# Causal mask as rows of the key and query stacks, with the maxima and the convolution placed anew

## What was changed

- The mask becomes 26 further rows of both stacks (`marks`): the products of query marks and key marks are 0 where a key is allowed and hugely negative where not. Rows 96 to 98 of the queries are zero during the maxima; a DMA from `padding` zeroes them before each reload. GpSimd makes the marks once at the start, a DMA shifts them to partition 96, and ScalarE copies them into the four stacks. The mask matmuls go; the scores of a head are now five matmuls with 755 columns, where before five had 1,126. The DMAs that wrote ones go too.
- The second bank of `mx` is reduced by one instruction into three columns, two of which one small minimum joins before the maxima are split (`nm_joined`).
- In steps with X and M the heads 5, 8 and 13 score no maxima; the last three are scored at the end of the step, between the transposes and the projection out. The first half of the maxima is split at head 10 (before 8) and transposed at head 14 (before 10).
- A convolution tile is done in two pieces of 3 and 2 taps over heads 0 and 1, 2 and 3, 5 and 6 (before whole in heads 2, 3, 4). The transposes of n1 move from heads 6 to 8 to 7 to 9. In steps without X the convolution comes in heads 1 to 3.
- Routing and the residues of q and k lie elsewhere on VectorE, and `WORK` is ordered to match: logits and top at head 8 (6 and 7), index 9 (8), one-hot 10 (9), chosen 11 (10), weights 12 (11), and positions stay at 13; residues 11, 12 and 15 (10, 11 and 14). The transposes of n2 go to heads 3 and 6 (2 and 3), the gate's logits to 7 (5).

```diff
@@ -27,6 +27,16 @@
 LOADS = sum(copies for copies, _, _ in Q_RUNS) + len(K_RUNS)
 SROWS = HS * len(Q_PART)
 XROWS = SROWS + PARTS
+FIVE = 5
+MARKS = -(-128 // FIVE)
+MROWS = XROWS + MARKS
+assert MROWS <= 128
+QUERY_MARKS = [2.0 ** (72 - 26 * i) for i in range(FIVE)]
+KEY_MARKS = [-2.0 ** (26 * i - 52) for i in range(FIVE)]
 E, HID, TOPK = 16, 128, 4
...
+MAXIMA_AT = [0, 1, 2, 3, 4, 6, 7, 9, 10, 11, 12, 14, 15]
+CONV_AT = [0, 2, 5]
 F32 = mybir.dt.float32
...
@@ -80,12 +94,12 @@
-WORK = ([("tb", 0, "T"), ("mt", 1, "E"), ("tb", 1, "T"), ("conv", 0, "F"), ("rt", 0, "R"), ("conv", 1, "F"), ("rt", 1, "R"), ("tb", 2, "T"),
-         ("conv", 2, "F"), ("onorm", 0, "E"), ("lg", 0, "R")] + [("n1t", t, "F") for t in range(NT)]
-        + [("onorm", 1, "E"), ("qk", 0, "F"), ("mt", 0, "M"), ("qk", 1, "F"), ("rk", 0, "R"), ("onorm", 2, "E"), ("qk", 2, "F"), ("qk", 3, "F"),
-           ("onorm", 3, "E"), ("v", 0, "F"), ("ot", 0, "E"), ("ot", 1, "E")] + [("out", t, "E") for t in range(NT)] + [("v", 1, "F"), ("v", 2, "F")])
-FIRST_WORK = ([("conv", t, "F") for t in range(NT)] + [("n1t", t, "F") for t in range(NT)] + [("qk", u, "F") for u in range(3)]
-              + [("mt", 0, "M"), ("qk", 3, "F")] + [("v", t, "F") for t in range(NT)])
+WORK = ([("tb", 0, "T"), ("conv", 0, "F"), ("mt", 1, "E"), ("tb", 1, "T"), ("conv", 1, "F"), ("rt", 0, "R"), ("tb", 2, "T"),
+         ("onorm", 0, "E"), ("conv", 2, "F"), ("rt", 1, "R"), ("n1t", 0, "F"), ("lg", 0, "R"), ("n1t", 1, "F"), ("n1t", 2, "F"),
+         ("onorm", 1, "E"), ("qk", 0, "F"), ("qk", 1, "F"), ("rk", 0, "R"), ("onorm", 2, "E"), ("mt", 0, "M"), ("qk", 2, "F"), ("qk", 3, "F"),
+         ("onorm", 3, "E"), ("v", 0, "F"), ("ot", 0, "E"), ("ot", 1, "E")] + [("out", t, "E") for t in range(NT)] + [("v", 1, "F"), ("v", 2, "F")])
+FIRST_WORK = ([("conv", t, "F") for t in range(NT)] + [("n1t", t, "F") for t in range(NT)] + [("qk", u, "F") for u in range(2)]
+              + [("mt", 0, "M"), ("qk", 2, "F"), ("qk", 3, "F")] + [("v", t, "F") for t in range(NT)])
 PER_BATCH = {"conv": NT, "n1t": NT, "qk": 4, "v": NT, "onorm": GROUPS, "ot": KC, "mt": 2, "out": NT,
              "rt": KC, "lg": 1, "rk": 1, "tb": 3}
 AHEAD = {"F": 2, "M": 1, "E": 0, "R": -1, "T": 1 - B}
...
                         wait_apart(sp, parts_ready, 4 * f + 2 * half + 2)
-                        wait_apart(sp, stack_in[half], 16 * LOADS * f)
+                        wait_apart(sp, stack_in[half], stacked(f - 1))
                         sp.dma_start(qk_scratch[half].rearrange("q a p t -> p q a t"),
                                      qkp[:, :, :, half, :]).then_inc(qk_stored[half], 16)
                         if X:
                             wait_apart(sp, ex_ready, H * s + (half + 1) * HH)
                         wait_apart(sp, qk_stored[half], 16 * (f + 1))
+                        if X:
+                            sp.dma_start(Qs[p][SROWS:XROWS, half * HH:(half + 1) * HH, :],
+                                         padding[0:PARTS, 0:TP // 2].bitcast(BF16).unsqueeze(1).to_broadcast([PARTS, HH, TP])
+                                         ).then_inc(stack_in[half], 16)
                         for copies, part, row in Q_RUNS:
                             for c in range(copies):
...
@@ -578,28 +604,26 @@
                 def maxima_scores(m, h):
                     if h % HH == 0:
-                        pe.wait_ge(stack_in[h // HH], 16 * LOADS * (m + 1))
+                        pe.wait_ge(stack_in[h // HH], stacked(m))
+                    if h == 0 and m < 2:
+                        pe.wait_ge(marks_ready, 2 * (m + 1))
                     q, k = Qs[m % 2], Ks[m % 2]
                     wait(pe, mxa_done, H * m + h)
-                    pe.matmul(mx[:, 0, 256:T], ident_bf[:], mask_bf[:, 0, 0:T - 256], start=True, stop=False, skip_group_check=True)
-                    pe.matmul(mx[:, 0, 0:T], q[0:SROWS, h, 256:TP], k[0:SROWS, h, 0:T], start=False, stop=True,
-                              skip_group_check=True).then_inc(mxa_ready, 1)
+                    pe.matmul(mx[:, 0, 0:256], q[0:SROWS, h, 256:TP], k[0:SROWS, h, 0:256], start=True, stop=True)
+                    pe.matmul(mx[:, 0, 256:T], q[:, h, 256:TP], k[:, h, 256:T], start=True, stop=True).then_inc(mxa_ready, 1)
                     wait(pe, mxb_done, H * m + h)
-                    pe.matmul(mx[:, 1, :].rearrange("p (a c) -> p a c", a=2)[:, :, 0:128], ident_bf[:], mask_bf[:], start=True, stop=False, skip_group_check=True)
-                    pe.matmul(mx[:, 1, 0:128], q[0:SROWS, h, 0:128], k[0:SROWS, h, 0:128], start=False, stop=False, skip_group_check=True)
-                    pe.matmul(mx[:, 1, 128:384], q[0:SROWS, h, 128:256], k[0:SROWS, h, 0:256], start=False, stop=True,
-                              skip_group_check=True).then_inc(mxb_ready, 1)
+                    pe.matmul(mx[:, 1, 0:128], q[:, h, 0:128], k[:, h, 0:128], start=True, stop=True)
+                    pe.matmul(mx[:, 1, 128:256], q[0:SROWS, h, 128:256], k[0:SROWS, h, 0:128], start=True, stop=True)
+                    pe.matmul(mx[:, 1, 256:384], q[:, h, 128:256], k[:, h, 128:256], start=True, stop=True).then_inc(mxb_ready, 1)
                 def exp_scores(h):
                     if h % HH == 0:
                         pe.wait_ge(nmax_in[h // HH], 16 * PARTS * (s + 1))
-                    if h == 0:
-                        pe.wait_ge(ones_in, 16 * 2 * PARTS)
                     q, k = Qs[p], Ks[p]
                     wait(pe, exp_done, H * s + h)
-                    pe.matmul(ex[:, 0, 0:T], k[:, h, 0:128], q[:, h, 0:T], start=True, stop=True)
-                    pe.matmul(ex[:, 1, 0:T - 128], k[:, h, 128:256], q[:, h, 128:T], start=True, stop=True)
-                    pe.matmul(ex[:, 1, T - 128:T], k[:, h, 256:TP], q[:, h, 256:TP], start=True, stop=True).then_inc(ex_ready, 1)
+                    pe.matmul(ex[:, 0, 0:T], k[0:XROWS, h, 0:128], q[0:XROWS, h, 0:T], start=True, stop=True)
+                    pe.matmul(ex[:, 1, 0:T - 128], k[0:XROWS, h, 128:256], q[0:XROWS, h, 128:T], start=True, stop=True)
+                    pe.matmul(ex[:, 1, T - 128:T], k[0:XROWS, h, 256:TP], q[0:XROWS, h, 256:TP], start=True, stop=True).then_inc(ex_ready, 1)
...
@@ -622,14 +646,15 @@
                         mm = pe.transpose(w[:, 128 * t:128 * (t + 1)], oT_raw[:, g % 2, 128 * t:128 * (t + 1)], ident[:])
                     mm.then_inc(rawt_ready, 1)
-                def conv(t):
-                    w = bank("conv", t)
-                    if t == 0:
+                def conv(t, first, last):
+                    w = bank("conv", t) if first == 0 else work[:, plan(s, "conv", t)[0], :]
+                    if t == 0 and first == 0:
                         pe.wait_ge(x_in, 16 * (f + 1))
-                    for c in range(CONTEXT):
+                    for c in range(first, last):
                         mm = pe.matmul(w[0:ROWS[t], 0:D], xT[:, 128 * t + c:128 * t + c + ROWS[t]], convw[:, c, :],
                                        start=(c == 0), stop=(c == CONTEXT - 1))
-                    mm.then_inc(conv_ready, 1)
+                    if last == CONTEXT:
+                        mm.then_inc(conv_ready, 1)
...
@@ -698,38 +723,42 @@
                         slots_table(h // 2, 0)
                     if X:
                         exp_scores(h)
-                        if M:
-                            maxima_scores(m, h)
+                        if M and h in MAXIMA_AT:
+                            maxima_scores(m, MAXIMA_AT.index(h))
                     elif M and h >= FIRST_MAXIMA:
                         maxima_scores(m, h - FIRST_MAXIMA)
+                    if F and not X and 1 <= h < 4:
+                        conv(h - 1, 0, CONTEXT)
+                    if F and X and h - 1 in CONV_AT:
+                        conv(CONV_AT.index(h - 1), 3, CONTEXT)
+                    if F and X and h in CONV_AT and h != 5:
+                        conv(CONV_AT.index(h), 0, 3)
                     if X and h == 1:
                         transpose_maxima(s, 1)
-                    if F and 2 <= h < 5:
-                        conv(h - 2)
-                    if R and 2 <= h < 2 + KC:
-                        transpose_n2(s, p, h - 2)
+                    if R and h in (3, 6):
+                        transpose_n2(s, p, h // 3 - 1)
                     if X and h == 5:
                         transpose_raw(0)
-                    if R and h == 5:
+                        if F:
+                            conv(2, 0, 3)
+                    if F and (7 if X else 6) <= h < (10 if X else 9):
+                        transpose_n1(h - (7 if X else 6))
+                    if R and h == 7:
                         gate_logits(s)
-                    if F and 6 <= h < 9:
-                        transpose_n1(h - 6)
                     if X and h == 9:
                         transpose_raw(1)
                     if F and h in (10, 11):
                         project_qk(h - 10)
```

(151 more changed lines are left out.)

16 lines of the change are left out of this document (8 added, 8 removed).

## What the kernel has to compute

```python
h = relu(conv5(x) @ W + b); h = gamma * (h - mean) * rsqrt(var + eps) + beta
qkv = layernorm(h) @ attn_W + attn_b                  # 16 heads, q, k, v of 16
scores = where(key <= query, k . q / 4, -10000)
h = h + (softmax(scores over keys) @ v) @ out_W + out_b
n = layernorm(h); top 4 of 16 by softmax(n @ gate_w.T), weights renormalised
h = h + sum_k weight_k * w2_k(silu(w1_k n) * w3_k n) + shared expert
```

## Where the time went without the edit

| | before |
|---|---|
| time, median of 3 | 724.25 us (722.38 to 724.37) |
| the profiled execution | 724.96 us, span 723.2 us |
| PE, PEld busy | 601.4 us (83%), 434.0 us (60%) |
| DVE, POOL, ACT busy | 512.8 us (71%), 413.2 us (57%), 275.4 us (38%) |
| one exponential of a head (ACT, 128x742) | 787 ns |
| maximum of 371 columns, of 256 columns (DVE) | 538 ns, 414 ns |
| PE clock, share of full | 0.936 |

### One profiled run, no edit

The page is one execution under the profiler, slowest core; times in us unless marked ns, Lnnn a source line. Parts: engine busy times, 40 slices in busy tenths (PEclk is TensorE's granted clock), DMA queues, the critical chain, the costliest instruction groups (busy, mean ns, idle before and its releaser), DMA issues.

```text
span 723.2 us, 14242 instructions
## 1 busy us (share of the span) xinstructions
PE 601.4 (83%) x4020; PEld 434.0 (60%) x4020; DVE 512.8 (71%) x1844; ACT 275.4 (38%) x601; POOL 413.2 (57%) x643
## 2 busy tenths in 40 slices
PE   5857998998988889889988699988999999999000
PEld 4633655755656557557555466767788888888000
DVE  4356775785866857867867546587877888888495
ACT  1301354454453443544554345434344444443000
POOL 5320354544966948838758256545676666655375
PEclk9877999999999999999999889999999999999555
DMA  5263606628157165283389233435695555552695
GB/s 164 66 143 79 131 13 140 182 62 184 59 118 162 57 151 123 63 175 91 92 185 341 65 106 81 123 92 161 191 281 161 176 159 149 157 158 72 255 412 198
DMA packets 65500, 104.50 MB, mean 144 GB/s; under 512 B 13544, under 2 KB 52407, under 8 KB 65041
## 3 DMA queue, kind: packets, MB, share of 16 engines
q1 hardware_dynamic: 48673, 73.96, 38.8%
q0 software_dynamic: 11840, 24.98, 10.2%
q10 hardware_dynamic: 4912, 4.65, 2.1%
HBM read 60.21 MB, written 44.95 MB: 145 GB/s over the span
## 4 chain that ended last, share of the span: by engine, by line
PE 48%; DVE 15%; POOL 13%; issue 6%; ACT 3%; DMA 1%; SPq 0%; POOLq 0%; DVEq 0%
PE ex L831 13%; PE pv L845 7%; PE work L817 4%; PE pv L614 4%; POOL expert_rows L1511 4%; POOL total L1609 3%; PE mx L831 3%; PE work L650 3%; DVE nmax L1158 2%; PE mx L839 2%; POOL P L1522 2%; POOL rstd L1544 2%; PE work L630 1%; PE ex L600 1%; DVE nmax L1161 1%
## 5 line engine op out<-in xcount | busy, mean ns | idle before, releaser
L1595 POOL DMA_INDIRECT results<-scaled,place_i x108 | 105.4, 976 | 65.9 <-issue 50.6
L900 ACT ACTIVATE P<-ex 128x742 f32<-128x742 f32 x128 | 100.8, 787 | 45.0 <-PE ex L602 43.3
L1511 POOL DMA_INDIRECT expert_rows<-n,row_i x96 | 101.8, 1061 | 20.5 <-issue 19.9
L831 PE MATMUL ex<-w,rowsT 128*128 (+1 forms) x432 | 111.6, 381 | 1.0 <-ACT rowsT L1022 0.7
L1522 POOL TENSOR_SCALAR_AFFINE_SELECT P<-P 128x256 f32<-128x256 f32 x128 | 52.4, 409 | 65.2 <-ACT P L900 64.2
L1158 DVE TENSOR_REDUCE nmax<-mx 128x1 f32<-128x371 f32 x128 | 68.9, 538 | 21.2 <-PE mx L585 20.8
L845 PE MATMUL pv<-w,hiddenT 128*128 (+1 forms) x264 | 79.1, 382 | 0.2 <-DVE scaled L1404 0.2
L831 PEld LDWEIGHTS ex<-w,rowsT 128*128 128x128 f32 x432 | 73.7, 190 | 7.5 <-issue 1.7
L1022 ACT ACTIVATE rowsT<-work 128x256 f32<-128x256 f32 x132 | 50.6, 383 | 62.0 <-PE work L817 60.4
L1365 DVE COPY hiddenT<-mx 128x128 f32<-128x128 f32 x132 | 38.4, 291 | 45.1 <-PE mx L839 44.7
L1544 POOL TENSOR_TENSOR rstd<-mv,neg_half 128x1 f32<-128x1 f32 (+1 forms) x48 | 27.9, 581 | 60.2 <-DVE mv L1232 58.4
(11 more groups left out here) (207 smaller groups left out, 1312.6 us busy)
## 6 DMA issues: line engine op xcount, KB each, us to landing
rows<-expert_rows SPq DMA_DIRECT2D x108, 134.5 KB
yc<-results SPq DMA_DIRECT2D x24, 512.0 KB, 10.8
qk_scratch<-qkp SPq DMA_DIRECT2D x16, 576.0 KB, 4.1
Qs<-qk_scratch SPq DMA_DIRECT2D x96, 96.0 KB, 3.2
w<-w_in SPq DMA_DIRECT2D x3, 2176.0 KB
Ks<-qk_scratch SPq DMA_DIRECT2D x16, 288.0 KB, 4.8
Ks<-qk_scratch SPq DMA_DIRECT2D x16, 192.0 KB, 5.2
expert_rows<-n SPq DMA_DIRECT2D x24, 128.0 KB
```

The source lines that it names most:

```text
L831: mm = pe.matmul(hid_place(j), rowsT[:, j % 2, 128 * c:128 * (c + 1)], w13[:, c, bass.ds(expert[n], 1), :].rearrange("p a h -> p (a h)") i ...
L900: nc.scalar.activation(P[:, h % 8, :, :], ex[:, :, 0:T], ACT.Exp).then_inc(exp_done, 1)
L1511: nc.gpsimd.indirect_dma_start(out=expert_rows, out_offset=bass.IndirectOffsetOnAxis(ap=row_i[0:ROWS[t], n:n + 1], axis=0), in_=n2[0:ROWS[ ...
L1595: nc.gpsimd.indirect_dma_start(out=results, out_offset=bass.IndirectOffsetOnAxis(ap=place_i[:, u:u + 1], axis=0), in_=scaled[:, u, :], in_ ...
```

## Expected

GpSimd was taken to bound heads 0 to 7, TensorE and VectorE heads 8 to 15. Six steps save 8 us, the seventh 2, the start costs 2: 724.25 - 10 + 2 is 716 us, range 706 to 725.

## Timing with the edit

Change in run time: +1.5%.

The kernel became slower: 733.28 us (median of 4, 732.0 to 737.56) against 723.32 (median of 4) for the kernel before on the same chip, a ratio of 1.0152 with a 95% interval of 1.0127 to 1.0178 (ratios are those on record; the quotient of the two medians is 1.0138). The forecast was 716 us, 706 to 725.

What follows compares the result with a forecast made beforehand.

Steps and rivals of the forecast that it cites:

- The limits in the two halves of a step: Attention steps: GpSimd leads in heads 0 to 7; TensorE and VectorE lead in turn in heads 8 to 15.
- the earlier convolution: Heads 0 to 7: it can fill GpSimd's one wait for another engine, 0.74 us before the first hcur, winning some 0.6 us.
- 49.7 us on all six steps: Six attention steps, taken as 49.7 us apart, each losing 1.3 us of its time; together 8 us.
- 0.15 us a head on TensorE and 0.07 on VectorE: Heads 8 to 15: 371 fewer columns save TensorE about 0.15 us a head; one 384-column reduction saves VectorE 0.07.
- some 2 us a step: Heads 8 to 15: total saving per step, with skipping heads 8 and 13 taking about 1 us of VectorE each.
- the splitting and the index search: Maxima splitting and index search move from the half where VectorE waits into heads 9 and 10, costing about 1 us.
- The start: Before the first maxima: ScalarE's four copies of the marks, 5 to 6 us each from 33 us, cost 2 us.
- The other side: Stack loads queue behind maxima sent after head 14; landing 2 us late each step gives 728 us; slower, chance 0.13.

## Afterwards

### Why the prediction was wrong

**Main cause.** The kernel is slower because SyncE now sends the first half of the maxima late and in front of the store of q and k. With heads 5, 8 and 13 skipped, that half is complete only after head 9, is split at head 10 and copied at head 14. SyncE, which takes its work in program order, sends these maxima first and stores and loads q and k for the next step behind them. In the changed kernel q and k stood ready at 204.23 us, the store was issued at 208.19, and Ks was there at 221.28, 1.52 us after TensorE wanted it; the next such wait ended at 273.17, 51.9 us later, where a step took 49.8 before. With the send moved behind the loads of the first half and nothing else changed, the kernel took 721.85 us, ratio 1.0015 to the kernel before; with the send where the change has it, 733.28, ratio 1.0152. That one call is worth 1.4% of the time, all of the net loss.

What kept the change from winning is the rest of the skipping. With the maxima back in all 16 heads, split at head 8 and sent early, and all the rest of the change kept, the kernel took 712.37 us, ratio 0.9841 (0.9788 to 0.9893). So the skipping, with all that moves for it, costs some 3%: 1.4% by the send's place and 1.7% by the rest (1.3% by the medians). This second part isn't of one piece, since the clock differs too: in steps 2 to 5 it was 0.97, 0.97, 0.93 and 0.93 with the send moved, and 0.97 and three times 1.00 with the maxima back.

The Trainium skill, "DMA: Bandwidth & Descriptors", section "Anatomy of one DMA — SWDGE (gpsimd) path", says that DMA engines don't wait on semaphores and that a wait happens on the issuing sequencer before dispatch. It says so beside DMAs that GpSimd issues; for SyncE's the trace agrees: SyncE waits for the copy of the maxima until 206.09 us, and the store behind it, whose data are there, isn't started.

**The limits in the two halves of a step.** The prediction took GpSimd as the limit of heads 0 to 7 and expected 0.6 us from the earlier convolution. For a late step that was right in kind and near in size: at the full clock heads 0 to 8 took 20.1 us before, 19.9 with the marks and the one reduction alone, and 19.0 with the convolution and the routing moved as well. But the same move made heads 8 to 15 longer, from 16.0 to 17.7 us, so that a late step lost by it (48.7 to 49.6). What it won lies in the first two steps, in which GpSimd sends no rows: 46.2 and 48.2 us before, 43.3 and 44.6 with the maxima in their heads and all else changed (47.2 and 48.8 with the marks and the one reduction alone, at a granted clock of 0.96 and 0.97). The prediction had put 49.7 us on all six steps, which only four of them take, and one gain on all.

**The marks and the one reduction.** It put 0.15 us a head on TensorE and 0.07 on VectorE. Alone, the two parts took TensorE's busy time from 601.4 to 595.7 us and VectorE's from 512.8 to 504.9, and the kernel took 724.4 us against 723.63. This isn't because they save nothing. In the two late steps in which the clock stayed at 2.4 GHz a step took 48.7 us against 49.8 before; in the two in which it fell, to a granted 0.90 and 0.93, it took 51.9 and 50.3. The reduction of 384 columns takes 549 ns and 0.47 us of the chain, where the two that it replaces took 0.53, so its 0.07 us was right; the minimum before each split takes it back in part, 0.16 us and a wait behind it. The contraction over 125 rows and not 96 costs nothing: the weight loads of both take 98 and 96 ns, the matmuls 217 and 220. The Trainium skill, "TensorE: Matmul & The Clock Gate", section "LDWEIGHTS (loading the stationary operand)", says the same of the load: it goes by columns and not by the rows of the contraction.

**The step of the prediction that failed.** It let heads 8 to 15 become shorter: "some 2 us a step" for skipping heads 8 and 13, less about 1 us for the splitting and the index search that move into heads 9 and 10. They became longer, from 16.6 to 18.6 us in step 3 at the full clock. The marks and the one reduction took off 0.6 us; moving the convolution and the routing put on 1.7; skipping three heads' maxima, with the late split and the late send, put on another 0.9, where 2 less had been expected. Skipping a head takes its 1 us from VectorE where VectorE waits for others anyway (2.31 us for GpSimd's rstd at head 8 in the changed kernel, 3.89 us across head 8 in the kernel with the skipping alone), and puts the splitting into heads 9 to 12, where it doesn't wait. With nothing but the skipping put into the kernel before, late send and late split included, it took 728.58 us, ratio 1.0071; the clock fell in each of its late steps, so this number is not the skipping's work alone.

**The start.** It was forecast to cost 2 us and won 3.6: the first exponential came at 75.40 us, 79.01 before. The copies of the marks took 5.3 us each, within the 5 to 6 put down, though 6,144 elements at the exponential's 0.79 us for 742 would be 6.5. They began at 29.74 and not at 33 us. The DMAs that wrote the ones, six that ScalarE issued from 5.22 us on, are gone, and ScalarE's first work, which waits for the load of qkb, began at 12.49 us and not at 16.85; that the one is the reason for the other is argued from the two traces alone. The maxima began at 40.42 us (41.60 before), and the convolution, no longer behind them, was done when they began.

**The other side.** The prediction named the mechanism, that the loads queue behind the maxima sent after head 14, and put 0.13 on it. The last load's issue was to move from 213.00 us to 217 and did move, in the step's own time, from 39.5 to 46.6 us after the first exponential (262.75 less 223.25, 266.39 less 219.80). The error was to hold a step's heads 8 to 15 as shorter, so that the reserve looked large enough. That the loss feeds back, a late head 0 delaying all that follows to the next send, was left out too; this is argued from the repeated wait and not tried. It was also not the send alone. The kernel before with only the maxima's transposing, copying and sending moved to head 14 took 721.41 us, ratio 0.9993; its store was 2.6 us later than before and its loads landed just in time. That the price comes when longer heads 8 to 14, the send and the zeroing DMA (0.79 us on SyncE) add up is argued from these numbers; no run leaves out the zeroing DMA.

**What stays open.** The experiments don't divide what the skipping costs beyond the send: they changed the split's head, the residues' heads and the three maxima at the end together, and the clock changed with them. That the late split is its larger part is read from VectorE's timeline and not tried by itself. The clock's part is open too: the two kernels with the maxima in their old heads and without marks kept it at the full level in steps 0 to 5, every other kernel lost it in some of them, and no run shows what decides it. Step 6 is 6.6 us longer than before (10.4 less 3.8). One wait of 3.93 us in it is for the second half of the maxima, whose send went out behind late loads at 386.33 us, and its granted clock was 0.78, for 0.92 before; with the first send moved the step took 42.1 us at 0.88.

### What to carry to other kernels

Before moving work to a later place, look at who sends its result and what stands behind that send in the same queue: a transfer that isn't urgent and whose data come late belongs behind those whose data are there. Ask of each moved piece whether the engine has a wait at the old place and at the new one; work taken from a wait and put into a full stretch costs its whole length, even if the engine's sum falls. And measure the parts of a change by themselves: here all but the skipping won some 1.6%, the skipping took some 3%, and the whole hid both. Then compare single steps at the same granted clock before calling a part worthless: the marks saved 1.1 us in a step at the full clock, and the total of their own run showed nothing.

### What the runs showed of the hardware that I had not expected

One reduction of 384 columns into three takes hardly longer (549 ns) than one of 371 columns into one (541 ns), and in the chain only 0.06 us less than two separate reductions of the same columns. TensorE's matmuls with 125 rows and with 96 rows take the same time. The clock was the larger surprise. In the kernel before TensorE's granted clock was 1.00 in each of steps 0 to 5; with only the marks and the one reduction, which is less work for TensorE, it was 0.90 and 0.93 in two of the late steps, and these took 51.9 and 50.3 us where their neighbours at 1.00 took 48.7. The kernel before and the one with only the late send have equal late steps (49.8 us), but step 6 took 40.8 us at 0.92 in the one and 37.9 at 1.00 in the other; they differ in the send's place as well. What TensorE did just before a fall doesn't tell it apart: in the two us ahead of one it was busy 0.75 us (changed kernel, 294.8 us), ahead of another all of them (send moved, 286.2 us).
